# Routed experts: all tokens at all experts, or tiles of 128 rows scattered to the experts' regions

## The edit

Each sequence is now routed inside its turn: its top experts, its weights and the rank of each token in its expert. GpSimd writes the sequence's rows by indirect DMA to slots `expert * 1024 + rank` of a DRAM buffer, `packed`, of 32 regions of 1,024 rows, which is filled with zeros at the start of the run. A mixture then runs the shared expert densely, and after it tiles of 128 rows in plain float32: one fixed tile for each expert, and 31 more (layer 1) or 15 more (layer 3) whose expert and rows come from a table that the kernel computes. Fixed tiles are fetched by plain DMA, the others by indirect DMA with the expert's weights (384 KB) and rows (128 KB). Each tile's output goes to a DRAM buffer of results. Each token's 4 or 2 result rows are gathered by indirect DMA and added with its weights: in layer 1 at the start of the sequence's next turn, in layer 3 at the end. The experts' weights are repacked on the host, the split parts are gone, and the interleaving lists are new ones.

SyncE, the buffer of zeros, the fixed tiles and the results:

```diff
+            for k in range(32):
+                load("packed", packed[k * NTOK:(k + 1) * NTOK].rearrange("(p a) d -> p (a d)", p=P), A["c_zero"])
...
+            def experts(L):
+                E, F = EXPERTS[L], FIRST_TILE[L]
+                for p in RP:
+                    sp.wait_ge(st("xnT", p), TURNS + turns_before(L))
+                load(f"{L}_dense", dense_w, A[f"{L}_experts"][E * P:E * P + P])
+                def fetch(t, what):
+                    if t >= E:
+                        return
+                    if t >= NW:
+                        sp.wait_ge(s("tile_down"), F + t - NW + 1)
+                    if "w" in what:
+                        sp.dma_start(ring_w[t % NW], A[f"{L}_experts"][t * P:t * P + P]).then_inc(s(f"tile_in{t % NW}"), 16)
+                    if "x" in what:
+                        sp.dma_start(ring_x[t % NW], packed[t * NTOK:t * NTOK + P]).then_inc(s(f"tile_in{t % NW}"), 16)
+                for t in range(NW):
+                    fetch(t, "w")
+                for p in RP:
+                    sp.wait_ge(st("scattered", p), scattered(L))
+                for t in range(NW):
+                    fetch(t, "x")
+                for t in range(TILES[L]):
+                    sp.wait_ge(s("tile_y"), F + t + 1)
+                    sp.dma_start(results[L][t * P:t * P + P], ring_y[t % 4]).then_inc(s(f"tile_out{t % 4}"), 16)
+                    fetch(t + NW, "wx")
+                    yield t
```

GpSimd, scatter, the other tiles and the gathers (what it replaces first):

```diff
-            def split_experts(L, n):
...
+            def scatter(L, i, p, rows):
+                pool.wait_ge(st("route_dve", p), nth(i, 3, 3 * turns_before(L) + 2))
+                if L == "L1" and i == 0:
+                    landed(pool, "packed")
+                for k in range(CHOICES[L]):
+                    if k:
+                        yield
+                    pool.indirect_dma_start(packed, bass.IndirectOffsetOnAxis(W[p].r_slot[:, k:k + 1], 0), rows, None)\
+                        .then_inc(st("scattered", p), 16)
+            def experts(L):
+                E, F = EXPERTS[L], FIRST_TILE[L]
+                pool.wait_ge(s("tables"), 1 + 2 * (L == "L3"))
+                for t in range(E, TILES[L]):
+                    pool.wait_ge(s("tile_down"), F + t - NW + 1)
+                    pool.indirect_dma_start(ring_w[t % NW], None, A[f"{L}_experts"],
+                                            bass.IndirectOffsetOnAxis(t_experts[:, t - E:t - E + 1], 0))\
+                        .then_inc(s(f"tile_taken{t % NW}"), 16)
+                    pool.indirect_dma_start(ring_x[t % NW], None, packed,
+                                            bass.IndirectOffsetOnAxis(t_rows[:, t - E:t - E + 1], 0))\
+                        .then_inc(s(f"tile_taken{t % NW}"), 16)
+                    yield t
+                pool.wait_ge(s("tables"), 2 + 2 * (L == "L3"))
+                for k in range(4):
+                    t = max(t for t in range(TILES[L]) if t % 4 == k)
+                    pool.wait_ge(s(f"tile_out{k}"), out_slot(L, k, t))
+            def gather(L, b, k, dst, sem):
+                pool.indirect_dma_start(dst, None, results[L],
+                                        bass.IndirectOffsetOnAxis(t_places[:, b, k:k + 1], 0)).then_inc(sem, 16)
...
             def rest(i, p):
+                if i + 1 < TURNS:
+                    yield
+                    pool.wait_ge(st("x_sum", p), x_nth(i, "moe"))
+                    for k in range(4):
+                        if k:
+                            yield
+                        gather("L1", PAIR * (i + 1) + p, k, gathered[p][:, k, :], st("gathered", p))
...
+                yield
+                yield from scatter("L3", i, p, W[p].h0)
...
+            for t in experts("L3"):
+                pass
+            for b in range(B):
+                for k in range(2):
+                    gather("L3", b, k, gathered3[:, b, k, :], s(f"tile_taken{b // 2}"))
```

TensorE, a sequence's route and a mixture's tiles:

```diff
+            def route(L, i, p):
+                w, b = W[p], PB[p]
+                E = EXPERTS[L]
+                n = PAIR * i + p
+                yield
+                landed(pe, "route")
+                pe.wait_ge(st("xnT", p), nth(i, 1, turns_before(L)))
+                mm(b[1][:, 256:256 + E], [(xnT[:, c, n * P:(n + 1) * P], gateT[L == "L3"][:, c, :]) for c in range(DC)])\
+                    .then_inc(st("route_pe", p), 1)
+                yield
+                pe.wait_ge(st("route_dve", p), nth(i, 3, 3 * turns_before(L) + 1))
+                pe.wait_ge(s("route_load"), 1 + n + B * (L == "L3"))
+                mm(b[1][:, 320:320 + E], [(w.r_tri if L == "L1" else tri, w.r_sums[:, 0:E]),
+                                          (ones[:], load[L == "L3"][:, 0:E])]).then_inc(st("route_pe", p), 1)
...
-            def moe(L, n):
...
+            def experts(L):
+                E, F = EXPERTS[L], FIRST_TILE[L]
...
+                for g in range(2):
+                    for m in range(2):
+                        ins = mm(bank[4 * g + 2 * m][:], [(dense_w[:, (2 * m + c) * P:(2 * m + c + 1) * P],
+                                                           xnT[:, c, g * 512:(g + 1) * 512]) for c in range(DC)])
+                    ins.then_inc(s("dense_up"), 1)
...
+                    pe.wait_ge(s("dense_prod"), 2 * (L == "L3") + g + 1)
                     for b in range(4):
...
+                        ins = mm(bank[DENSE_BANK[g][b // 2]][:, (b % 2) * D:(b % 2 + 1) * D],
+                                 [(dense_hid[g][:, b * P:(b + 1) * P], dense_w[:, 4 * P:6 * P])])
+                    ins.then_inc(s("dense_down"), 1)
...
+                def turn_x(t):
+                    pe.wait_ge(*tile_in(L, t))
+                    if t == 0:
+                        pe.wait_ge(s("dense_sum"), 5 * (L == "L3") + 3)
+                    if t >= 2:
+                        pe.wait_ge(s("tile_xT"), F + t - 1)
+                    for c in range(DC):
+                        ins = pe.transpose(bank[t % 2][:, c * P:(c + 1) * P], ring_x[t % NW][:, c * P:(c + 1) * P], ident[:])
+                    ins.then_inc(s("tile_T"), 1)
...
+                def up(t):
+                    pe.wait_ge(s("tile_xT"), F + t + 1)
...
+                    w, x = ring_w[t % NW], tile_xT[t % 2]
+                    for m in range(2):
+                        ins = mm(bank[2 + 4 * (t % 2)][:, m * P:(m + 1) * P],
+                                 [(w[:, (2 * m + c) * P:(2 * m + c + 1) * P], x[:, c * P:(c + 1) * P]) for c in range(DC)])
+                    ins.then_inc(s("tile_up"), 1)
...
+                def down(t):
+                    pe.wait_ge(s("tile_prod"), F + t + 1)
...
+                    mm(bank[3 + 4 * (t % 2)][:, 0:D], [(tile_hid[t % 2], ring_w[t % NW][:, 4 * P:6 * P])])\
+                        .then_inc(s("tile_down"), 1)
...
+                for t in range(-2, N):
+                    if t + 2 < N:
+                        turn_x(t + 2)
+                    if 0 <= t + 1 < N:
+                        up(t + 1)
+                    if t >= 0:
+                        down(t)
```

ScalarE, ahead of the up product and behind it:

```diff
+                def turned(t):
+                    act.wait_ge(s("tile_T"), F + t + 1)
...
+                    if L == "L1":
+                        for c in range(DC):
+                            ins = act.activation(tile_xT[t % 2][:, c * P:(c + 1) * P], bank[t % 2][:, c * P:(c + 1) * P],
+                                                 ACT.Copy, scale=ln2c[:, c:c + 1])
+                    else:
+                        ins = copy(tile_xT[t % 2], bank[t % 2][:, 0:D])
+                    ins.then_inc(s("tile_xT"), 1)
...
+                def silu(t):
+                    act.wait_ge(s("tile_up"), F + t + 1)
...
+                    act.activation(tile_sg[t % 2], bank[2 + 4 * (t % 2)][:, 0:P], ACT.Silu).then_inc(s("tile_silu"), 1)
```

VectorE, a sequence's route, the tile's product and output, and the sum over a token's rows:

```diff
+            def route(L, i, p):
...
+                dve.wait_ge(st("route_pe", p), nth(i, 2, 2 * turns_before(L) + 0))
+                if late:
...
+                dve.tensor_reduce(top, lg, AX, ALU.max, negate=True).then_inc(st("route_dve", p), 1)
+                yield
+                dve.wait_ge(st("route_exp", p), nth(i, 1, turns_before(L)))
+                K.after(K.done(dve.reciprocal(total, total)))
...
+                K.after(K.done(dve.max(w.r_top, choice)))
+                K.after(K.done(dve.max_index(w.r_top_ix, w.r_top, choice)))
+                K.after(K.done(dve.tensor_copy(chosen[:, n, 0:C], w.r_top_ix[:, 0:C])))
+                K.after(K.done(dve.tensor_tensor(hot, each(iota[:, 0:E]), chosen[:, n, 0:C].unsqueeze(2).to_broadcast([P, C, E]),
+                                                 ALU.is_equal)))
+                dve.tensor_reduce(sums, hot.rearrange("p k e -> p e k"), AX, ALU.add).then_inc(st("route_dve", p), 1)
+                yield
+                K.after(K.done(dve.tensor_tensor(part, hot, each(pr), ALU.mult)))
+                K.after(K.done(dve.tensor_reduce(w.r_small[:, 4:4 + C], part, AX, ALU.add)))
```

(173 more changed lines are left out.)

585 lines of the change are left out of this document (275 added, 310 removed).

## The program it belongs to

```python
# layer 1: E = 32 experts, top 4; layer 3: E = 16 experts, top 2; inner width 128
p = softmax(xn @ gate.T)                  # (1024, E), xn: the normalised rows
top, idx = top_k(p + bias, K)             # layer 3: top_k(p)
w = p[idx] / sum(p[idx])
y = sum_k w[k] * ((silu(xn @ Wg[idx_k]) * (xn @ Wu[idx_k])) @ Wd[idx_k])
x = x + y + (silu(xn @ sWg) * (xn @ sWu)) @ sWd      # shared expert, dense
```

## Where the time went without the edit

| | |
|---|---|
| median of 3 | 1545.63 us (1544.25 to 1546.52) |
| profiled execution | 1543.62 us, span 1541.8 us |
| TensorE busy | 1316.4 us (85%) |
| VectorE busy | 1119.3 us (73%) |
| ScalarE busy | 556.5 us (36%) |
| GpSimd busy | 336.8 us (22%) |
| chain that ended last | PE 73%, DVE 18%, ACT 5%; 54% of the span at line 659 |
| memory traffic | 46.09 MB read, 1.05 MB written |

### Its profile

One profiled execution on the slowest core, in us unless ns is written; L12 is line 12 of the kernel. 1 busy time (PEld: TensorE's weight loads), 2 busy tenths in 40 slices (PEclk: granted clock), 3 DMA queues, 4 the chain that ended last, 5 costly groups with the idle time before them and its releaser, 6 DMA issues.

```text
span 1541.8 us, 19555 instructions
## 1 busy us (share of the span) xinstructions
PE 1316.4 (85%) x6744; PEld 960.6 (62%) x6744; DVE 1119.3 (73%) x2692; ACT 556.5 (36%) x1343; POOL 336.8 (22%) x288
## 2 busy tenths in 40 slices
PE   3589986898768987799779999998979797978998
PEld 2246653565445754376668888887464646567887
DVE  6897678776788677968477777777565647467776
ACT  1254453363444642364322322322424241412222
POOL 0121012011111001210345454460010101045451
PEclk9799998999999998899889999998999999979999
DMA  9500000000000000000371111110000000001100
GB/s 299 179 8 1 1 1 1 8 0 1 1 0 8 1 1 0 1 1 1 79 191 41 51 42 50 51 46 6 4 4 4 4 4 4 1 1 51 51 20 27
DMA packets 59381, 48.03 MB, mean 31 GB/s; under 512 B 6896, under 2 KB 56464, under 8 KB 58672
## 3 DMA queue, kind: packets, MB, share of 16 engines
q1 hardware_dynamic: 59312, 47.15, 10.4%
HBM read 46.09 MB, written 1.05 MB: 31 GB/s over the span
## 4 chain that ended last, share of the span: by engine, by line
PE 73%; DVE 18%; ACT 5%; issue 2%; POOL 1%; DMA 1%; SPq 0%; DVEq 0%; ACTq 0%; POOLq 0%
PE bank L659 54%; PE bank L835 7%; PE bank L997 4%; ACT pairs L1064 2%; PE bank L820 2%; PE bank L990 1%; DVE pairs L546 1%; PE bank L785 1%; PE bank L684 1%; DVE pairs L1341 1%; DVE pairs L1334 1%; DVE pairs L1335 1%; PE bank L976 1%; DVE pairs L1497 1%; DVE pairs L1512 1%
## 5 line engine op out<-in xcount | busy, mean ns | idle before, releaser
L659 PE MATMUL bank<-parts 128*128 128x512 f32 (+1 forms) x2400 | 428.3, 341 | 20.4 <-DVE arena L1686 11.9
L659 PEld LDWEIGHTS bank<-parts 128*128 128x128 f32 x2400 | 375.7, 193 | 72.8 <-DVE arena L1686 12.8
L594 POOL TENSOR_TENSOR pairs<-pairs,neg_half 128x1 f32<-128x1 f32 x104 | 60.2, 578 | 846.5 <-DVE pairs L1342 846.5
L659 PE MATMUL bank<-arena,pairs 128*128 128x512 f32 (+3 forms) x640 | 221.8, 493 | 24.4 <-ACT pairs L1064 16.5
L1064 ACT ACTIVATE pairs<-bank 128x512 f32<-128x512 f32 (+4 forms) x272 | 144.0, 553 | 259.0 <-PE bank L659 67.4
L659 PE MATMUL bank<-pairs 128*128 128x128 f32 (+1 forms) x704 | 171.6, 386 | 32.5 <-DVE pairs L546 20.4
L1718 DVE SCALAR_TENSOR_TENSOR x_sb<-bank,arena,x_sb 128x256 f32<-128x256 f32 x400 | 165.8, 476 | 20.8 <-PE bank L659 19.4
L659 PEld LDWEIGHTS bank<-arena,pairs 128*128 128x128 f32 (+1 forms) x640 | 110.8, 181 | 108.7 <-issue 67.8
L659 PEld LDWEIGHTS bank<-pairs 128*128 128x128 f32 x704 | 99.5, 202 | 69.5 <-issue 53.4
L562 POOL TENSOR_TENSOR parts<-arena,ones 128x768 fp32r<-128x768 f32 x50 | 93.2, 1865 | 200.5 <-PE bank L659 192.7
L1211 ACT ACTIVATE pairs<-bank 128x512 f32<-128x512 f32 x100 | 59.9, 599 | 195.8 <-PE bank L659 195.8
(11 more groups left out here) (175 smaller groups left out, 1649.0 us busy)
## 6 DMA issues: line engine op xcount, KB each, us to landing
arena<-L_ffn_weg SPq DMA_DIRECT2D x32, 128.0 KB, 2.2
arena<-L_ffn_weu SPq DMA_DIRECT2D x32, 128.0 KB, 2.3
arena<-L_ffn_wed SPq DMA_DIRECT2D x32, 128.0 KB, 2.4
arena<-L_ffn_W SPq DMA_DIRECT2D x2, 1024.0 KB, 5.8
arena<-ctx SPq DMA_DIRECT2D x16, 128.0 KB, 2.3
arena<-L_xattn_Wq SPq DMA_DIRECT2D x1, 2048.0 KB, 13.8
arena<-L_xattn_Wo SPq DMA_DIRECT2D x1, 2048.0 KB, 18.2
arena<-L_ffn_wq SPq DMA_DIRECT2D x1, 2048.0 KB, 11.0
```

Source lines behind the costliest of these rows:

```text
L594: ins = pool.tensor_tensor(w.st[:, 2:3], w.st[:, 1:2], neg_half[:, 0:1], ALU.pow)
L659: ins = pe.matmul(o, l, r, start=(k == 0), stop=(k == len(pairs) - 1))
```

## Forecast, written ahead of the run

Mixtures were taken as TensorE-bound before, with TensorE and transfers about alike per tile after. 1545.6 us less 114 us in the mixtures plus 55 us in the attention phases gave about 1487 us, range 1410 to 1575 us.

## Timing with the edit

Change in run time: +1.5%.

The changed kernel takes 1568.82 us (1562.23 to 1573.34, 4 runs) against 1545.26 us before: a ratio of 1.0149, 95% interval 1.011 to 1.0187. It is about 24 us slower, where 58 us less was forecast. The profiled execution took 1567.23 us, its span is 1565.5 us.

A forecast was written before the change was run, and what follows sets the result against it.

The forecast's parts named there:

- 2.6 us a tile: Mixture loops over tiles: TensorE and transfers alike, plus hand-offs and indirect transfers; 164 us for 63 tiles, 81 us for 31.
- TensorE's work (2.15 us): Each mixture tile: six products 128 wide at 295 ns and one 256 wide at 382 ns, 2.15 us.
- the transfers at the best rate of the page before (2.2 us): Each mixture tile: 640 KB of weights, rows and result at 299 GB/s, 2.2 us.
- 275 and 142 us: TensorE time of the removed split products: 1,584 in layer 1 take 275 us, 816 in layer 3 take 142 us.
- 114 us: Mixture stages of layers 1 and 3: from about 288 and 164 us to 202 and 136 us, 114 us less.
- 55 us of routing, sums and GpSimd's transfers: Attention phases: about 96 us of VectorE steps for routes and sums, of which 55 us lie on the path.
- the chain of small vector steps: Attention phases: VectorE gets some 5 us of small dependent steps for each of 16 routes.
- The zeros: Start of the run: 33.5 MB, over 110 us at 299 GB/s, ahead of the next turn's loads, with just room for them.
- The stated way to slower: Indirect transfer holds GpSimd over 2 us: later tiles 5 us, final gathers 40 us, turns delayed, 1610 us; slower overall 0.24.
- 55 us for the dense expert, the fill and the borders: Layer 3 mixture outside its tile loop: 20 us for dense expert and fill, 35 us exposed at borders with 16 gathers.

## Review

### Why the prediction was wrong

**Main cause: the loop over tiles waits for its own round trip.** This is why the kernel became slower and not faster. The forecast took 2.6 us a tile, as the larger of TensorE's work (2.15 us) and the transfers at the best rate of the page before (2.2 us), with a margin for hand-offs. Measured were 3.6 us in layer 1 and 3.5 us in layer 3, with TensorE busy for 52 to 57% and the transfers at 172 to 224 GB/s. Both bounds were bounds of rate, and the time from freeing a place to having it filled again was in neither. The four places (buffers, used in turn) for weights and rows hold only two tiles in a round trip, since tile t+4 is fetched when tile t is done and its transposes stand ahead of the down product of tile t+2. The round trip is two issues (2 x 0.95 us on GpSimd, with 0.3 us between, in the later tiles), 3 to 4 us to landing, and the products that stand between. With eight places and the rest as it was the kernel took 1446.5 us in place of 1568.8, 122 us less, a ratio of 0.9355 to the kernel before. The three loops fell from 318.0 to 204.5 us. This alone turns the loss of 1.5% into a gain of 6.5%, so the step that failed is the 2.6 us a tile: by the measured starts (224 us and 106 us) the loops took 330 us where 245 us was taken, 85 us more.

That TensorE's 2.15 us came near was luck. The forecast took a tile as seven instructions at the mean duration of one in the rows before (295 or 382 ns). The trace has twelve, two transposes and ten for the five float32 products, and they overlap: a set of twelve that starts at 958.27 us is through at 960.04, in 1.77 us, at a granted clock of 1.00.

**The kernel's removed work was priced rightly.** The forecast had 275 and 142 us for the 2,400 split products, and the page before has 428.3 us of busy time for them. They are gone, and with the tiles' own products in their place TensorE's busy time fell from 1316 to 1130 us. The stages of the mixtures should have shrunk by 114 us. They shrank by about 52 us (47.6 us of a stretch that holds one turn of layer 2 as well, and 4.3 us at the end). With eight places the same two stretches are 119.8 and 53.5 us shorter than before.

**The attention phases were underrated.** The forecast let 55 us of routing, sums and GpSimd's transfers lie on the path. Measured were 39 us in the first phase and 37 us in the second, 76 us, besides the first turn of the second. The mechanism that it named, the chain of small vector steps, was not the main one in the first phase: with routing left out, that phase ended at 790.2 us in place of 794.3, the second fell by 17 us, and the kernel by 27 us, to 1541.7 us. Taking out the scatters (the indirect writes of each sequence's rows) as well changed it by 4 us more, inside the spread. What the forecast did not price is the new interleaving, the order in which the steps of a turn's two sequences are issued: the kernel before with the new lists alone took 1585.6 us, 39 us more than before, with 30 us in the first phase (its end at 785.1 us in place of 755.2) and 11 us in the second. But the old order put back for the first phase in the kernel without routing left that phase at 786.0 us, so the order is one sufficient cause and something else that the change added is another. What that is stays open. TensorE's granted clock over the first phase is lower in each of these kernels (0.89 to 0.92, against 0.95 before), and no run tells whether that is a cause or goes with the longer waits.

**The zeros cost nothing that shows.** The 33.5 MB were on their way at 332 GB/s in the mean of 78 to 157 us and were over by 162 us. The forecast feared only for the first turn's end: the second sequence of the first turn ended at 220 us in place of 226, and in the kernel without routing and with the old order, which writes the same zeros, the first xnT was at 187.8 us, as before. No run left the zeros out.

**The stated way to slower was not the one that came true.** It had an indirect transfer hold GpSimd for over 2 us; one takes 0.95 us and the next starts 0.3 us later. The 16 gathers at the end run from 1537.1 to 1556.9 us, 20 us, where I took 40 in that case. From the last tile's transposes at 1528.7 us to the end at 1565.5 it took 37 us. All that lies outside the loop in the stage of layer 3 is 56 us (162.6 less 106.2), where the forecast had 55 us for the dense expert, the fill and the borders.

**The clock fell, but did not set the pace of the tiles.** In the changed kernel the mean granted clock is 0.881 against 0.947 before. In its loop over the later tiles the ten instructions of five products took 1.49 us from 958.55 us, where the granted clock was 1.00 (2.4 GHz). From 962.75 they took 2.50 us: TensorE had waited 2.44 us before their transposes, and between 963 and 965 us the granted clock was 0.51, near the lower level of 1.2 GHz. The page "TensorE: Matmul & The Clock Gate" of the Trainium skill describes this in its section "HAM oscillation — how this bites in real kernels": where the compute of a tile is shorter than its wait for the transfer, the engine starts the next at the lower clock. The trace agrees in kind, though here the clock fell half a microsecond after the work had started again. But the kernel with eight places has a mean clock of 0.885 and is 122 us faster, and over the fixed tiles of layer 1 it has 0.87 against 0.89 and takes 80.0 us in place of 111.3, so the clock is not what cost the time there.

### What to carry to other kernels

A ring is as deep as the number of tiles between the instruction that frees a place and the one that needs it again, not as its number of places: here four places gave two. Price such a loop as the larger of the rates and of (issue + flight + use) over that number, with the durations of the rows. With a deeper ring look for the next bound: here it was the issue on GpSimd, 2.50 us a tile. And treat an interleaving list as a change of its own, to be timed alone on the kernel before.

### What was not expected of the hardware

- Indirect transfers are cheap to issue: 942 to 970 ns of GpSimd each for the fetches of rows, 0.3 us from one to the next, and 3.4 us (rows) or 3.9 us (weights) from issue to landing, against 3.3 us for the plain ones.
- The transfers from DRAM to DRAM ran at 332 GB/s over 78 to 157 us, where hardly anything else was moved (4 GB/s there before), above the 299 GB/s that I took as the ceiling from the page before. The loops with eight places had 274 to 292 GB/s in the mean, and one slice of that kernel's page, with fetches of tiles and the next layer's weights, has 335. So 299 GB/s was no ceiling.
- Fewer instructions and less busy time on TensorE, VectorE, ScalarE and GpSimd (1130, 945, 515 and 314 us against 1316, 1119, 557 and 337) went with a longer run.
